# A Mamba layer with attention and experts behind it: batch 0 leaves out the output projection, residual and normalisation that it did on zeros

**Profiler page.** The page is one execution under the profiler, slowest core; times in us unless marked ns, Lnnn a source line. Parts: engine busy times, 40 slices in busy tenths (PEclk is TensorE's granted clock), DMA queues, the critical chain, the costliest instruction groups (busy, mean ns, idle before and its releaser), DMA issues.

```text
span 3712.8 us, 119843 instructions
## 1 busy us (share of the span) xinstructions
PE 3466.3 (93%) x52062; PEld 1576.1 (42%) x52062; DVE 3257.6 (88%) x3103; ACT 2588.5 (70%) x3896; POOL 1783.7 (48%) x1563
## 2 busy tenths in 40 slices
PE   6999999999999999999599999999999999999997
PEld 3545555554555545455332323324233232332322
DVE  6899989988999998998599797997979979799796
ACT  4665757666575766656259597695976959769598
POOL 5787878878887887888131210312103121031210
PEclk8999999999999999999799999999999999999999
DMA  4444535444453544434250602406024060240600
GB/s 114 129 125 110 147 100 138 122 127 117 107 153 99 139 119 130 122 102 130 79 83 2 92 24 37 79 2 93 23 39 77 2 91 25 38 78 2 92 13 13
DMA packets 145233, 307.76 MB, mean 83 GB/s; under 512 B 24485, under 2 KB 64069, under 8 KB 144453
## 3 DMA queue, kind: packets, MB, share of 16 engines
q1 hardware_dynamic: 144708, 300.10, 35.7%
HBM read 230.68 MB, written 35.13 MB: 72 GB/s over the span
## 4 chain that ended last, share of the span: by engine, by line
PE 21%; ACT 11%; DVE 9%; issue 9%; DMA 1%; SPq 0%; ACTq 0%; DVEq 0%; POOL 0%
ACT probs L1549 10%; PE ps L1339 7%; PE ps L1324 5%; DVE neg_max L1663 2%; PE ps L1374 2%; PE ps L1441 2%; PE ps L1285 1%; PE ps L1354 1%; PE ps L1386 1%; DVE acc L1815 1%; DVE att L1722 1%; DVE acc L1803 1%; DVE x1T L1645 1%; DVE acc L1748 1%; DVE x1T L1643 1%
## 5 line engine op out<-in xcount | busy, mean ns | idle before, releaser
L352 POOL TENSOR_TENSOR z<-z,c_rep 128x1024 f32<-128x1024 f32 x512 | 1412.5, 2770 | 330.9 <-DVE z L868 322.4
L1549 ACT ACTIVATE probs<-ps,e_scale 128x512 f32<-128x512 f32 x2048 | 1243.4, 696 | 109.9 <-PE ps L1324 108.4
L868 DVE TENSOR_TENSOR_SCAN z<-dA,ps 128x1024 f32<-128x1024 f32 x512 | 1157.9, 2278 | 132.7 <-PE ps L410 86.1
L1663 DVE TENSOR_REDUCE neg_max<-ps 128x1 f32<-128x1024 f32 x1024 | 1190.3, 1218 | 40.4 <-PE ps L1285 38.9
L710 ACT ACTIVATE dA<-rep,a_rep 128x1024 f32<-128x1024 f32 x512 | 565.6, 1142 | 219.7 <-DVE z L868 216.3
L410 PEld LDWEIGHTS ps<-diag,u_t 64*64 64x64 f32 x32768 | 532.3, 135 | 389.9 <-issue 389.4
L1324 PE MATMUL ps<-q_st,k_st 50*128 50x512 f16 x2048 | 638.8, 384 | 32.8 <-ACT probs L1549 27.8
L410 PE MATMUL ps<-diag,u_t 64*64 64x64 f32 x32768 | 599.5, 222 | 59.3 <-DVE z L868 43.6
L1339 PE MATMUL ps<-probs,v_h 128*32 128x256 f32 x8192 | 648.5, 391 | 0.6 <-ACT o_sb L1556 0.6
L1285 PE MATMUL ps<-k_st,q_st 48*128 48x512 f16 x2048 | 604.6, 383 | 7.0 <-DVE neg_max L1663 6.1
L429 PE MATMUL ps<-z,eye 128*64 128x512 f32 x2048 | 509.8, 618 | 3.1 <-POOL z L352 2.3
(11 more groups left out here) (187 smaller groups left out, 3083.9 us busy)
## 6 DMA issues: line engine op xcount, KB each, us to landing
c_rep<-c_scratch SPq DMA_DIRECT2D x512, 256.0 KB, 4.0
rep<-delta SPq DMA_DIRECT2D x128, 256.0 KB, 4.5
q_st<-qk_halves SPq DMA_DIRECT2D x192, 128.0 KB, 10.1
k_st<-qk_halves SPq DMA_DIRECT2D x192, 128.0 KB, 10.6
qk_halves<-qk_parts SPq DMA_DIRECT2D x32, 512.0 KB, 11.1
x_nat<-in_x SPq DMA_DIRECT2D x9, 1024.0 KB, 8.5
x_rows<-x_nat SPq DMA_DIRECT2D x9, 1024.0 KB, 7.2
xT<-in_xT SPq DMA_DIRECT2D x8, 1024.0 KB, 7.2
```

Source lines behind the costliest of these rows:

```text
L352: pool.tensor_tensor(z[:, k % ZR, :], z[:, k % ZR, :], c_rep[:, slot, :], ALU.mult).then_inc(s_zc, 1)
L868: dve.tensor_tensor_scan(z[:, k % ZR, :], dA[:, k % AR, :], pair(1 + k % 2), 0.0, ALU.mult, ALU.add).then_inc(s_z, 1)
L1549: act.activation(probs[:, kt, half * HALF:(half + 1) * HALF], ps[:, ring_bank(("probs", h, 2 * kt + half)), :], ACT.Exp, scale=e_scale[:, ...
L1663: dve.tensor_reduce(neg_max[:, h % 2, qt:qt + 1], pair(qt % 2), AX.X, ALU.max, negate=True).then_inc(s_mx, 1)
```

**Old kernel.**

| what | before |
|---|---|
| median of three runs | 3720.38 us |
| profiled execution's own time | 3714.56 us |
| its span | 3712.8 us |
| mean granted TensorE clock | 0.978 of full speed |
| busy in the span: PE, DVE, ACT, POOL | 3466.3, 3257.6, 2588.5, 1783.7 us |
| output projection matmuls on PE (L441), nine sets | 137.4 us, 576 records |
| scans on DVE (L868) | 512, 2278 ns each |
| multiplications by C on POOL (L352) | 512, 2770 ns each |

**Computes.**

```python
# x: (8, 1024, 256) float32; d_in = 512, 16 states, dt rank 64
def mamba(x):
    hs, res = split(x @ w_in.T)                   # 512 channels each
    hs = silu(causal_conv4(hs))
    dt, B, C = split(hs @ w_xproj.T)              # 64, 16, 16
    delta = softplus(dt @ w_dt.T + b_dt)
    # z = exp(delta*A) * z + delta*hs*B ;  y = sum_n z*C + hs*D
    y = selective_scan(hs, delta, -exp(A_log), B, C, D)
    return (y * silu(res)) @ w_out.T

x = layernorm(x + mamba(x))                       # the phase that the change touches
x = layernorm(x + attention(x) + top2_of_8_experts(x))
```

**Patch.** Batch b finishes batch b-1 under a condition `if b`, and the counts of all semaphores involved go down by one batch. Batch 0 issues no output projection, residual add, statistics or normalisation, and no store. The clearing of `s_res` on GpSimd, the first load of x and the first load of `w_out` ahead of batch 0 are gone, as are the reload of `w_hs` over it in batch 0 and the extra slot of x1. Everything for the batches 1 to 7 and the end of the phase stays as it was, at the same unit numbers.

```diff
-        CONSTS = 5 + M
+        CONSTS = 4 + M
...
-                sp.wait_ge(s_st, c * 16)
+                if c > 1:
+                    sp.wait_ge(s_st, (c - 1) * 16)
...
-                if more:
-                    sp.wait_ge(s_o, (b + 1) * 4)
+                if more and b:
+                    sp.wait_ge(s_o, b * 4)
                     load_w_hs()
...
-                store_x1(b)
+                if b:
+                    store_x1(b - 1)
...
-            load_x(0)
-            load_w_out(0)
             first_c(0)
             for b in range(NB):
                 units(b, b < NB - 1)
-            store_x1(NB)
-            sp.wait_ge(s_st, (NB + 1) * 16)
+            store_x1(NB - 1)
+            sp.wait_ge(s_st, NB * 16)
...
-            pool.memset(s_res[:, :, :], 0.0).then_inc(s_const, 1)
...
                     if k == 10:
                         pe.wait_ge(s_ut, b * M + 2)
-                        pe.wait_ge(s_wo, (b + 1) * 16)
-                        out_proj(b, 0)
-                    if k == 11:
-                        out_proj(b, 1)
+                    if k == 10 and b:
+                        pe.wait_ge(s_wo, b * 16)
+                        out_proj(b - 1, 0)
+                    if k == 11 and b:
+                        out_proj(b - 1, 1)
...
                     if k == 18:
                         pe.wait_ge(s_xt, (b + 1) * 16)
-                        pe.wait_ge(s_r, b * 4 + 3)
+                        if b:
+                            pe.wait_ge(s_r, b * 4 - 1)
                         res_proj(b, 0, 0)
...
                         pe.wait_ge(s_x2, (b + 1) * 16)
-                        pe.wait_ge(s_wh, (b + 2) * 16)
+                        pe.wait_ge(s_wh, (b + 1) * 16)
...
                         softplus_log(b, 2)
-                        log_var(b)
-                    if k == 24:
-                        inv_std(b)
+                    if k == 23 and b:
+                        log_var(b - 1)
+                    if k == 24 and b:
+                        inv_std(b - 1)
...
-                    if k == 32:
-                        ln_out(b, 2, 6)
+                    if k == 32 and b:
+                        ln_out(b - 1, 2, 6)
...
-                    if k == 13:
-                        residual(b, 0)
-                        residual(b, 1)
+                    if k == 13 and b:
+                        residual(b - 1, 0)
+                        residual(b - 1, 1)
...
+                    if k == 19 and b:
+                        ln_stats(b - 1)
                     if k == 19:
-                        ln_stats(b)
                         gate(b, 0)
...
-    d["x1"] = nc.dram_tensor("x1_rows", (NB + 1, T, H), F32, kind="Internal").ap()
```

More of the change, by code:

```diff
@@ L272, in units @@
                 else:
-                    sp.wait_ge(s_st, (b + 1) * 16)
+                    sp.wait_ge(s_st, b * 16)
                     load_x(b)
@@ L488, in units @@
                         pe.wait_ge(s_ut, b * M + 2)
-                        pe.wait_ge(s_wo, (b + 1) * 16)
-                        out_proj(b, 0)
-                    if k == 11:
-                        out_proj(b, 1)
[L493 to L502, removed]
+                    if k == 10 and b:
[3 more added lines that the diff above has]
+                        out_proj(b - 1, 1)
+                    if k == 12 and b:
+                        out_proj(b - 1, 2)
+                    if k == 14 and b:
+                        out_proj(b - 1, 3)
+                        out_proj(b - 1, 4)
+                    if k == 15 and b:
+                        out_proj(b - 1, 5)
+                    if k == 16 and b:
+                        out_proj(b - 1, 6)
+                        out_proj(b - 1, 7)
                     if k == 18:
                         pe.wait_ge(s_xt, (b + 1) * 16)
-                        pe.wait_ge(s_r, b * 4 + 3)
+                        if b:
+                            pe.wait_ge(s_r, b * 4 - 1)
                         res_proj(b, 0, 0)
                     if k == 19:
-                        pe.wait_ge(s_r, b * 4 + 4)
+                        if b:
+                            pe.wait_ge(s_r, b * 4)
                         res_proj(b, 0, 1)
@@ L582, in _ @@
             for t in range(TT):
-                out_proj(NB, t)
+                out_proj(NB - 1, t)
         @block.scalar
@@ L722, in units @@
                         softplus_log(b, 2)
-                        log_var(b)
-                    if k == 24:
-                        inv_std(b)
+                    if k == 23 and b:
+                        log_var(b - 1)
+                    if k == 24 and b:
+                        inv_std(b - 1)
                     if k == 27:
                         res_silu(b, 1)
+                    if k == 30 and b:
+                        ln_out(b - 1, 0, 2)
                     if k == 30:
-                        ln_out(b, 0, 2)
                         take_u(b, 2)
-                    if k == 32:
-                        ln_out(b, 2, 6)
-                    if k == 34:
-                        ln_out(b, 6, 8)
+                    if k == 32 and b:
+                        ln_out(b - 1, 2, 6)
+                    if k == 34 and b:
+                        ln_out(b - 1, 6, 8)
                     if k == 36:
@@ L771, in _ @@
                 units(b, b < NB - 1)
-            log_var(NB)
-            inv_std(NB)
-            ln_out(NB, 0, TT)
+            log_var(NB - 1)
+            inv_std(NB - 1)
+            ln_out(NB - 1, 0, TT)
         @block.vector
@@ L880, in units @@
                         make_diag(b, 3)
-                    if k == 13:
-                        residual(b, 0)
-                        residual(b, 1)
[L884 to L894, removed]
+                    if k == 13 and b:
+                        residual(b - 1, 0)
+                        residual(b - 1, 1)
+                    if k == 14 and b:
+                        ln_sums(b - 1, 0)
+                    if k == 15 and b:
+                        residual(b - 1, 2)
+                    if k == 16 and b:
+                        ln_sums(b - 1, 1)
+                        residual(b - 1, 3)
+                    if k == 17 and b:
+                        ln_sums(b - 1, 2)
+                    if k == 18 and b:
+                        ln_sums(b - 1, 3)
+                    if k == 19 and b:
+                        ln_stats(b - 1)
                     if k == 19:
-                        ln_stats(b)
                         gate(b, 0)
@@ L954, in _ @@
             for a in range(4):
-                residual(NB, a)
-                ln_sums(NB, a)
-            ln_stats(NB)
+                residual(NB - 1, a)
+                ln_sums(NB - 1, a)
+            ln_stats(NB - 1)
 def attention_phase(nc, d):
@@ L1140, in load_x @@
             def load_x(b):
-                sp.dma_start(x_in[:, :, :], d["x1"][ds(b + 1, 1)].rearrange("o (t p) h -> p (o t) h", p=P)).then_inc(s_x, 16)
+                sp.dma_start(x_in[:, :, :], d["x1"][ds(b, 1)].rearrange("o (t p) h -> p (o t) h", p=P)).then_inc(s_x, 16)
             sp.dma_start(ident[:, :], d["ident"]).then_inc(s_wq, 16)
```

**Forecast.** TensorE was taken to set the pace in units 10 to 20 of batch 0: 15.4 us of removed projections, less about 1 us at GpSimd, the next floor, gives 14 to 15 us (0.4%), so 3705 us, range 3692 to 3714.

**Effect.** Change in run time: -0.26%.

The changed kernel takes 3704.11 us (median of 20 runs, 3694.34 to 3712.77) against 3715.78 us for the kernel before in as many runs. The ratio is 0.9974 with a 95% interval of 0.9966 to 0.9982: 3715.78 x 0.0026 = 9.7 us faster, between 6.7 and 12.6. The two medians themselves lie 11.7 us apart.

A forecast was written before the change was run, and what follows sets the result against it.

The forecast's parts named there:

- The time and the side: Whole kernel: 3705 us, range 3692 to 3714; chances: faster by over 0.5% 0.30, within 0.5% 0.66, slower by over 0.5% 0.04.
- The main cause: Units 10 to 20 of batch 0: TensorE sets the pace without a gap; removing its output projection saves 15.4 us.
- VectorE's savings overlap TensorE's rather than add to them: Same stretch: VectorE's 2.7 us of adds, 2.9 us of statistics and 3.2 us of waits bring nothing beyond TensorE's gain.
- all 15.4 us of TensorE are on the path: Units 10 to 20 of batch 0: the 64 removed matmul records, 15.4 us, count in full toward the gain.
- The next floor, GpSimd: Units 11 to 20 of batch 0: nine GpSimd products of 2.36 us back to back would bring unit 20 to 113.7 us.
- the 1 us allowed for waits: GpSimd in that stretch: about 1 us off the gain for a few waits and products slowed while VectorE is busy.
- The 15.9 us of room: GpSimd's unit 20 in batch 0 could start 15.9 us earlier, at 113.7 instead of 129.62 us.
- The seven other batches do the same work as before: Batches 1 to 7 and the attention: same work as before, with no term in the sum.
- The prologue: First microseconds of the kernel: leaving out the memset brings nothing, as 7.05 us of waiting for a load follow it.
- The rival with the clock: Thinner stretch: TensorE's clock halves, remaining matmuls take 54 us instead of 42.2, kernel 3732 us; no chance of its own.

**Why the prediction was right, and where it was off.**

**The time and the side.** The prediction was 3705 us in a range of 3692 to 3714, most likely within 0.5%. Measured were 3704.11 us and 0.26% less than before. The gain was put too large, 14 to 15 us against 9.7 (6.7 to 12.6). That the time came within 1 us is luck: the three runs of before that were at hand had a median of 3720.38 us, and twenty runs have 3715.78 us, so an error of 4.6 us in the base and one of about the same size in the gain (15.4 us from 3720.38 to 3705, 11.7 us between the medians of twenty) cancelled.

**The main cause** was named rightly: the 32 matmuls of the output projection that batch 0 did on zeros stood on TensorE, which had no idle time there. With these matmuls alone put back into the changed kernel it took 3718.04 us against 3718.2 us for the kernel before (ratio 1.0002), and scan 21 of batch 0 (VectorE's scan of unit 21, the first behind the stretch) started 0.6 us earlier than before instead of 13.0. While they stand, all else that the change left out brings 0.6 us.

**"VectorE's savings overlap TensorE's rather than add to them"** was half right. Without TensorE's matmuls, VectorE's residual adds and statistics bind next. With the matmuls alone left out of the kernel before, VectorE ran scans, adds and statistics without a gap between 104 and 120 us. From scan 10 to scan 21 that kernel took 33.5 us, where the kernel before took 42.4 and the changed kernel 30.2 and 30.4: the matmuls alone are worth 8.9 us there, the work of VectorE behind them 3. The stretch needed both removals, and the change has both, so the sum for it was not harmed. The reading that all 15.4 us of TensorE are on the path by themselves was wrong.

**The next floor, GpSimd.** Forecast was unit 20 at 113.7 us plus about 1 us, and it starts at 115.86 us after, 13.8 us earlier than before. Six products in a row took 14.18 us, 2.36 each, as reckoned. The term that was sized wrong is the 1 us allowed for waits: between units 11 and 20 GpSimd waited 3.6 us for VectorE. Some 1.0 us of it stands ahead of units 13 and 14, behind the stop of TensorE of 1.40 us in unit 13 (1.48 in a second execution). The largest part, 2.55 us, stands ahead of unit 20: its scan comes behind the gate product of unit 19, which waits for sums of TensorE. The kernel before has a wait at the same place, 3.63 us, and reckoning all nine products back to back passed over it. The 15.9 us of room, less 3.6, are 12.3 us, and that is what the stretch gave: 12.2 and 11.9 us from scan 10 to scan 21 in two executions. Scan 21 started 13.0 and 12.0 us earlier in them, but 0.8 us of the 13.0 were there at scan 10 already; the second execution had 0.1 us there, so they are not the change's.

**"The seven other batches do the same work as before"**, and what stands behind unit 20 as well, was true of the work and not of the time. This is the term that was left out. TensorE fetches its program in blocks of 16 KB (411 packets of 6.73 MB in the page, 256 of its instructions each), and it can stop in the middle of a block of matmuls that waits for nothing: in eight executions all 104 such pauses of over 0.5 us in the Mamba phase begin after the 193rd or 194th of 256 instructions by the trace's count and end 1.2 to 1.7 us after a 16 KB packet has landed. Each of the eight stops of over 2.5 us (2.96 to 4.87) ends 8 to 11 us after a 1 MB load was issued; short ones come without such a load too. In unit 38 of batch 0 it stopped for 3.13 us, then ran four matmul records in 3.68 instead of 1.98 us at a granted clock of 0.50, and 4.6 of the 13.0 us were given back by scan 44; in a second execution the stop at the same place was 1.62 us, and 1.4 us were given back. With that load issued some 46 us earlier, the stop was gone.

The change took 128 instructions out of TensorE's program (64 matmul records and as many weight loads; two semaphore instructions went with them), and so moved every later fetch against the loads. Batch 6 then has a new stop of 3.50 to 4.33 us and takes 221.9 us instead of 217.2 to 218.1; batch 3 loses its stops and takes 215.7 to 216.9 instead of 219.1 to 221.9. With 32 tiny matmuls in place of those removed, the old places were back in these batches: 216.6 us in batch 6 and 218.7 in batch 3. On the whole the moves came out even within the spread: from scan 64 to scan 511 the changed kernel took 1490.5 and 1495.1 us, the kernel before 1495.5 and 1495.0, and the variants 1489.2 to 1500.8. So no net cost in the seven other batches can be told from the spread. The Trainium skill ("Runtime: NRT & Kernel Launch", Instruction fetch mechanics) has the blocks as 16 KiB, 256 instructions, and the cost of crossing one as mostly hidden. The trace agrees with the block, at 16 KB and 256 instructions a packet, and not with the hiding where a large load is under way. The 128 instructions are half a block, and the stop of batch 6 moved by half a block with them.

**The balance.** At the last scan the changed kernel is 12.9 and 10.4 us ahead of the mean of two executions of before (1769.5 us), so 11.7 us in the mean. The part behind it, nearly all attention and the same program, took between 1941.8 and 1951.0 us in eight executions. That spread is as large as the gain; the difference between 11.7 us there and the measured 9.7 us is inside the interval.

**The prologue** had been given no part, and that was right: GpSimd waited 10.64 us for a load instead of clearing `s_res` and waiting 7.05. The first scan starts at 57.45 us after and at 56.63 in a second execution, and at 56.70 and 56.54 before.

**The rival with the clock** (half speed through the whole thinner stretch, 3732 us) did not come in the changed kernel: TensorE went on at full clock there in both executions. It did come in small. With only the load of the next x moved, which leaves TensorE's program as it was, a stop of 1.60 us in unit 13 was followed by a granted clock of 0.50 and eight matmul records in 3.44 instead of 1.94 us, and scan 21 came 1.7 us later than in the changed kernel's first execution. In the changed kernel's first execution a fall came right after the 3.13 us stop in unit 38, and it was over in a few microseconds.

**What to carry to other kernels.**

Work on zeros costs its full time when it stands on the engine that has no idle time in that stretch; what it does on engines that wait for that one is free, until the first is relieved, and then it binds next: take both out together. When you reckon the next floor, read the waits that the engine already has before you set its work back to back. In a long unrolled kernel, taking instructions out also shifts all later instruction fetches against the large loads; look for idle time marked "issue" in the middle of a block without a wait, count the engine's instructions up to it, and compare its places before and after. Moving a 1 MB load away from such a place took the stop away in the one case that was tried. For a gain of 0.3% take more than three runs of the base, and read the stage by scan starts, since the spread of an untouched phase can be as large as the gain.

**What the runs showed of the hardware.**

- TensorE can stop for 0.5 to 4.87 us for want of its own instructions. All 104 stops found are a whole number of 256 instructions apart, to within one, over eight executions. They fall behind the same record in two executions of one program (in batch 0 the 49th of unit 38's 64, the 113th from the start of unit 37's), while their length differs from one to the next (3.13 and 1.62 us).
- A stop of 3.13 us or 3.50 us was followed by four matmul records at half speed (3.68 and 3.32 us instead of 1.98), and so was one of 1.60 us (eight records in 3.44 us instead of 1.94); one of 1.62 us was not.
- GpSimd's product of 128 by 1024 took 2.36 us in units 11 to 20 with VectorE scanning, also back to back (six in 14.18 us); the mean of all 512 is 2.77 us.
- The attention phase varied by 9.2 us between executions of the same instructions. Why is open.
